# Two transformer layers: the first normalised tile and the first attention operands prepared one stage ahead

## The edit

A buffer set `first` and all twelve gain and shift vectors live for the whole program; the vectors are loaded once in the quantise stage. Each stage ahead of one that normalises now takes the statistics, the reciprocal root and the scaled rows of tile 0 for it: quantise, context keys and values, wide self attention, both cross attentions and the first feed forward. The stage itself skips these steps and transposes tile 0 from the shared buffer. The project stages read the queries, keys and values of attention step 0 back from device memory, into buffers that outlive the stage, ahead of the stores of their tile 6 (of 0 to 7); the narrow one fills the key and value buffers with ones on GpSimd first. Narrow attention then fills two pairs of buffers instead of three.

```diff
@@ -234,6 +234,8 @@
             qh, ql, tmp = sb("quot_hi", [P, K]), sb("quot_lo", [P, K]), sb("tmp", [P, K])
             pt, pb = ps("pt", [2 * K, P]), ps("pb", [P, 2 * K])
             x_in, id_done, v_done, stored = sem("x_in"), sem("id"), sem("v"), sem("st")
+            g_in = sem("g_in")
+            ahead_norm = self.first_buffers(sem)
             w_in = [sem("w_in_" + name) for name, _ in mats]
             ext_t, ends_b = sem("ext_t"), sem("ends_b")
...
@@ -255,11 +257,16 @@
                 for j, (name, rows) in enumerate(mats):
                     sp.dma_start(chunks(w, j), dram_view(ins["L0_xattn_" + name], j)).then_inc(w_in[j], 16)
                 sp.dma_start(x_sb[:, :, :], ins["x"].rearrange("b (k p) d -> p (b k) d", p=P)).then_inc(x_in, 16)
+                for k, (gain, shift) in enumerate(self.norms):
+                    for j, src in enumerate((gain, shift)):
+                        sp.dma_start(self.gains[:, k, j, :], ins[src].rearrange("(c p) -> p c", p=P), allow_slow_non_contiguous=True)\
+                            .then_inc(g_in, 16)
                 for j in now:
                     sp.wait_ge(v_done, STAGES - len(now) + j + 1)
                     sp.dma_start(dram_view(self.wq[mats[j][0]], j), chunks(w, j)).then_inc(stored, 16)
                 sp.wait_ge(stored, 16 * len(now))
                 sp.wait_ge(x_in, 16)
+                sp.wait_ge(g_in, 32 * len(self.norms))
...
@@ -267,6 +274,7 @@
                 pool.wait_ge(id_done, 1)
                 nc.gpsimd.affine_select(out=ident[:, :], in_=ident[:, :], compare_op=ALU.not_equal, fill=1.0,
                                         base=0, pattern=[[-1, P]], channel_multiplier=1).then_inc(id_done, 1)
+                self.first_rstd(pool, ahead_norm)
 
...
@@ -288,6 +296,8 @@
                     dve.wait_ge(w_in[j], 16)
                     step.done(v.tensor_reduce(ext[0:rows, j:j + 1], part(w, j), AX_X, ALU.max))
                     step.done(v.tensor_reduce(ext[0:rows, K + j:K + j + 1], part(w, j), AX_X, ALU.min, negate=True))
+                dve.wait_ge(x_in, 16)
+                self.norm_stats(dve, ahead_norm, x_sb, 0)
                 dve.wait_ge(ext_t, 1)
                 step.done(v.tensor_reduce(top[:, :], pt[:, :], AX_X, ALU.max))
...
@@ -362,6 +372,7 @@
                 turn(lambda w_, n, r, rd, dh, dl, z, d: v.scalar_tensor_tensor(out=n, in0=n, scalar=d, in1=w_, op0=ALU.mult, op1=ALU.subtract))
                 turn(lambda w_, n, r, rd, dh, dl, z, d: v.tensor_tensor(w_, w_, n, ALU.add))
                 assert step.n == STAGES, step.n
+                self.norm_xhat(dve, ahead_norm, x_sb, 0)
 
...
             @block.vector
             def _(dve):
+                self.norm_stats(dve, ahead_norm, x_sb, 0)
                 self.split_vector(dve, S, pieces)
+                self.norm_xhat(dve, ahead_norm, x_sb, 0)
                 for n in range(chunks):
...
-    def norm_load(self, sp, n, g, b):
-        for buf, src in ((n["g"], g), (n["b"], b)):
-            sp.dma_start(buf[:, :], src.rearrange("(c p) -> p c", p=P), allow_slow_non_contiguous=True).then_inc(n["gb_in"], 16)
+    def first_buffers(self, sem):
+
+        n = dict(self.first)
+        n["chain"], n["pool_chain"], n["turned"] = sem("first_chain"), sem("first_pool"), None
+        return n
+
+    def first_rstd(self, pool, n):
+        self.norm_constants(pool, n)
+        self.norm_rstd(pool, n, 0)
+
+    def take_first(self, dve, n):
+
+        dve.sem_inc(n["chain"], self.STATS_STEPS)
+
+    def skip_first(self, pool, n):
+        pool.sem_inc(n["pool_chain"], self.RSTD_STEPS)
 
...
-                ins = self.nc.tensor.transpose(n["tp"][:, c, j * P:(j + 1) * P], n["xhat"][:, j, c * P:(c + 1) * P],
+                rows = self.first["xhat"] if t == 0 else n["xhat"]
+                ins = self.nc.tensor.transpose(n["tp"][:, c, j * P:(j + 1) * P], rows[:, j, c * P:(c + 1) * P],
                                                ident[:, :])
...
@@ -697,12 +727,22 @@
 
             @block.sync
             def _(sp):
-                self.norm_load(sp, n, g, b)
                 for j in range(PIECES):
                     src, c = ((wq, wk, wv)[j * PIECE // L.dim], j * PIECE % L.dim)
                     sp.dma_start(piece(raw, j), src.rearrange("(c p) n -> p c n", p=P)[:, :, c:c + PIECE]).then_inc(w_in[j], 16)
                 for t in range(TILES):
                     bt, par = divmod(t, 2)
+                    if t == TILES - 2:
+                        for k in range(ring):
+                            sp.wait_ge(c_out[k], 16 * use * 2)
+                        for k in range(2):
+                            sp.wait_ge(v_out[k], 16 * (vunits // 2) * 2)
+                        if narrow:
+                            sp.wait_ge(ones_set, 2)
+                            self.narrow_loads(sp, L, 0, step0["q"], step0["k"], step0["v"], q_first, v_first)
+                        else:
+                            self.wide_rows(sp, 0, step0["q"], step0["k"], q_first)
+                            self.wide_values(sp, L, 0, step0["v"], v_first)
                     for kind, c in order_of(t):
                         if kind == "qk":
                             sp.wait_ge(c_ev, t * chunks + c + 1)
@@ -720,6 +760,8 @@
...
                     sp.wait_ge(v_out[k], 16 * (vunits // 2) * TILES)
+                sp.wait_ge(q_first, 16 * 12 if narrow else 32)
+                sp.wait_ge(v_first, 16 * (N // P) if narrow else 16)
...
@@ -729,7 +771,7 @@
                     nc.gpsimd.tensor_tensor(piece(w[1], j), piece(raw, j), piece(w[0], j).bitcast(F32), ALU.subtract).then_inc(w_lo, 1)
 
                 self.norm_constants(pool, n)
-                self.norm_rstd(pool, n, 0)
+                self.skip_first(pool, n)
                 for j in range(3):
                     low(j)
                 self.norm_rstd(pool, n, 1)
@@ -737,6 +779,9 @@
                     low(j)
                 for t in range(2, TILES):
                     self.norm_rstd(pool, n, t)
+                    if narrow and t == 4:
+                        nc.gpsimd.memset(step0["k"][:, :, :].bitcast(F32), 1.0).then_inc(ones_set, 1)
+                        nc.gpsimd.memset(step0["v"][:, :, :, :], 1.0).then_inc(ones_set, 1)
 
...
@@ -748,8 +793,7 @@
                     v.tensor_tensor(n["h"][1][t % 2][:, :, :], n["ht"][:, :, :], n["h"][0][t % 2][:, :, :].bitcast(F32), ALU.subtract)\
                         .then_inc(n["lo_done"], 1)
 
-                self.norm_stats(dve, n, x_sb, 0)
-                self.norm_xhat(dve, n, x_sb, 0)
+                self.take_first(dve, n)
                 self.norm_stats(dve, n, x_sb, 1)
...
@@ -779,7 +823,6 @@
                     a_.activation(n["h"][0][t % 2][:, :, :], n["ht"][:, :, :], ACT.Copy).then_inc(n["hi_done"], 1)
 
                 high(0)
-                act.wait_ge(n["gb_in"], 32)
                 self.norm_scale(act, n, 0)
                 high_rows(0)
                 for j in range(1, PIECES):
...
                 ring.each(pe, step)
 
 
-    def attend_narrow(self, L, x_sb, ident, wo, bo):
+    def narrow_loads(self, sp, L, i, q, k_, v, q_in, v_in):
+        G, HD = L.group, L.hd
+        rows = slice(i * G * HD, (i + 1) * G * HD)
+        for buf, pieces in ((q, (self.q[0], self.q[1], self.q[0])), (k_, (self.k[0], self.k[0], self.k[1]))):
+            for n, src in enumerate(pieces):
+                view = src[rows, :].rearrange("(j r e) t -> r e j t", j=2, r=2)
+                for r in range(2):
+                    row = 64 * r + HD * n
+                    sp.dma_start(buf[row:row + HD, :, :].bitcast(F32), view[r]).then_inc(q_in, 16)
+        view = self.v.rearrange("(r d) -> r d", d=G * HD)[i * N:(i + 1) * N, :].rearrange("(c p) (h d) -> p c h d", p=P, d=HD)
+        for c in range(N // P):
+            sp.dma_start(v[:, c, :, 0:HD], view[:, c, :, :]).then_inc(v_in, 16)
+
+    def attend_narrow(self, L, x_sb, ident, wo, bo, step0):
         nc = self.nc
...
@@ -1266,9 +1322,9 @@
         with ExitStack() as st:
             sb, ps, sem = self.open(st)
             slots_of, two = range(DEPTH), range(2)
-            q = [sb(f"q{k}", [P, 2, N], F32R) for k in slots_of]
-            k_ = [sb(f"k{k}", [P, 2, N], F32R) for k in slots_of]
-            vs = [sb(f"v{k}", [P, KC, G, W]) for k in slots_of]
+            q = [step0["q"]] + [sb(f"q{k}", [P, 2, N], F32R) for k in range(1, DEPTH)]
+            k_ = [step0["k"]] + [sb(f"k{k}", [P, 2, N], F32R) for k in range(1, DEPTH)]
+            vs = [step0["v"]] + [sb(f"v{k}", [P, KC, G, W]) for k in range(1, DEPTH)]
             probs = sb("probs", [P, NP, 2, HALF])
...
@@ -1323,12 +1370,12 @@
                             sp.dma_start(q[slot][row:row + 1, :, :].bitcast(F32).rearrange("o j (q t) -> o (j q) t", t=P),
                                          mm[i % 2][2 * QB * r:2 * QB * (r + 1), x, :]).then_inc(m_in[slot], 16)
 
+                sp.sem_inc(q_in[0], QLOADS)
```

(93 more changed lines are left out.)

62 lines of the change are left out of this document (27 added, 35 removed).

## What the kernel has to compute

```python
h = layer_norm(x, g1, b1)
x = attention(h, h, wq, wk, wv, wo, bo) + x          # self attention, 16 heads
h = layer_norm(x, g2, b2)
x = attention(h, context, wq, wk, wv, wo, bo) + x    # cross attention, 77 keys
h = layer_norm(x, g3, b3)
a, gate = split(h @ w1 + c1)
x = (a * gelu(gate)) @ w2 + c2 + x                   # 256 -> 2 x 1024 -> 256
```

## The kernel as it stood

| what | value |
|---|---|
| time, median of 3 | 4155.46 us |
| profiled execution | 4145.4 us, span 4143.5 us |
| TensorE matmul busy | 3840.2 us, 93% of the span |
| VectorE, ScalarE, GpSimd busy | 65%, 57%, 45% |
| mean granted clock of TensorE | 0.959 of full |
| statistics of one tile of 512 rows (first project stage) | VectorE 55.35 to 57.57 us |
| reciprocal root of that tile | GpSimd 57.73 to 60.41 us |
| scaling of its rows | VectorE 60.45 to 62.74 us |
| last reductions over the weights in the quantise stage | end at 28.45 us; the next step of VectorE at 29.00 us |
| fills of narrow attention's buffers, keys / values | 1.80 us / 0.95 us each, three pairs, from 163.2 us |

### Profiler output for the unedited kernel

The page is one execution under the profiler, slowest core; times in us unless marked ns, Lnnn a source line. Parts: engine busy times, 40 slices in busy tenths (PEclk is TensorE's granted clock), DMA queues, the critical chain, the costliest instruction groups (busy, mean ns, idle before and its releaser), DMA issues. The chain is left out here.

```text
span 4143.5 us, 63013 instructions
## 1 busy us (share of the span) xinstructions
PE 3840.2 (93%) x23695; PEld 2393.1 (58%) x23695; DVE 2706.8 (65%) x4469; ACT 2378.2 (57%) x3310; POOL 1859.0 (45%) x1202
## 2 busy tenths in 40 slices
PE   3799999995989997997999999999999969999899
PEld 2533443433557886885555555555555547777787
DVE  6599999953537654435676666666666537665665
ACT  1477777781543333445777777777777744443332
POOL 1278891001203102004878878878887843222200
PEclk9789999996889998999999999999999979999999
DMA  4745333405622006884222222222222110000100
GB/s 159 187 57 76 63 53 50 46 2 95 110 39 59 18 12 210 306 309 146 77 82 92 77 82 91 79 82 74 90 77 82 47 40 9 3 10 1 43 16 16
DMA packets 314173, 328.15 MB, mean 79 GB/s; under 512 B 129592, under 2 KB 232952, under 8 KB 309520
## 3 DMA queue, kind: packets, MB, share of 16 engines
q1 hardware_dynamic: 311216, 315.17, 28.6%
q0 software_dynamic: 2656, 8.97, 0.8%
HBM read 195.47 MB, written 127.55 MB: 78 GB/s over the span
## 5 line engine op out<-in xcount | busy, mean ns | idle before, releaser
L1814 POOL TENSOR_TENSOR f_sums<-f_sums,f_probs 128x1024 f32<-128x1024 f32 x384 | 916.7, 2387 | 113.8 <-ACT f_probs L1952 75.6
L1831 DVE TENSOR_REDUCE f_mx<-f_s 128x1 f32<-128x512 f32 x992 | 635.0, 682 | 338.5 <-PE f_s L1977 330.7
L1952 ACT ACTIVATE f_probs<-f_st 128x1024 f32<-128x1024 f32 x512 | 520.3, 1016 | 321.7 <-PE f_st L2021 321.3
L1503 ACT ACTIVATE f_probs<-f_st 128x512 f32<-128x512 f32 x1024 | 535.9, 601 | 168.1 <-PE f_st L1561 167.9
L1372 DVE TENSOR_REDUCE f_mx<-f_s 128x1 f32<-128x512 f32 x960 | 600.0, 683 | 30.3 <-PE f_s L1523 7.9
L1920 ACT ACTIVATE f_st<-f_shift 128x1024 f32<-128x1024 f32 x512 | 526.6, 1029 | 23.4 <-DMA f_shift<-shift 7.2
L2037 PE MATMUL f_acc<-f_probs,f_v 128*64 128x512 f32 x2048 | 494.0, 603 | 0.0
L1977 PE MATMUL f_s<-f_k,f_q 64*128 64x512 f32 x2976 | 479.3, 412 | 4.7 <-DVE f_mx L1831 4.7
L1977 PEld LDWEIGHTS f_s<-f_k,f_q 64*128 64x128 f32 x2976 | 268.2, 184 | 245.2 <-DVE f_mx L1831 127.8
L2021 PE MATMUL f_st<-f_q,f_k 64*128 64x512 f32 x3072 | 399.2, 390 | 5.2 <-ACT f_st L1920 5.2
L1561 PE MATMUL f_st<-f_q,f_k 50*128 50x512 f32 x1024 | 332.9, 473 | 6.9 <-ACT f_probs L1503 6.8
(11 more groups left out here) (355 smaller groups left out, 7847.8 us busy)
## 6 DMA issues: line engine op xcount, KB each, us to landing
q<-f_stage SPq DMA_DIRECT2D x80, 512.0 KB, 2.8
k<-f_stage SPq DMA_DIRECT2D x80, 512.0 KB, 2.8
f_q<-q SPq DMA_DIRECT2D x32, 1024.0 KB, 5.0
f_k<-k SPq DMA_DIRECT2D x32, 1024.0 KB, 7.4
f_shift<-shift SPq DMA_DIRECT2D x32, 1024.0 KB, 4.7
v<-f_v_stage SPq DMA_DIRECT2D x64, 256.0 KB, 3.1
f_v<-v SPq DMA_DIRECT2D x32, 512.0 KB, 4.0
f_q<-q SPq DMA_DIRECT2D x96, 128.0 KB, 4.3
```

The lines of the kernel that those rows point to most:

```text
L1503: a_.activation(probs[:, n % NP, e % 2, :], stb[k % 3][:, :], ACT.Exp, scale=L.scale).then_inc(p_ready, 1)
L1814: g_.tensor_tensor(out, out, probs[:, n % NP, :, :], ALU.add).then_inc(sum_done, 1)
L1831: v.tensor_reduce(mx[:, i % 2, c:c + 1], bank[u % 3][:, :], AX_X, ALU.max).then_inc(s_free, 1)
L1952: a_.activation(probs[:, s % NP, :, :], stb[s % 2][:, :, :], ACT.Exp, scale=L.scale).then_inc(p_ready, 1)
```

## Forecast, written ahead of the run

TensorE is busy 93% of the span, so only its waits at stage starts could pay: 33 - 3.5 - 4 + 3 + 7 = 35 us gained, so 4120 us, 80% range 4100 to 4141.

## Timing with the edit

Run time stayed within half a per cent, down by 0.41%.

The changed kernel takes 4141.75 us (median of 15 runs, 4123.63 to 4150.31) against 4156.39 us (15 runs, 4145.25 to 4173.49). The ratio of the times is 0.9959, 95% interval 0.9944 to 0.9975: some 17 us gained (the medians differ by 14.6 us) of the 35 forecast. A second measurement, beside the experiments, gave 0.9904 (0.9872 to 0.9937), which is 40 us. The two profiled executions show no gain at all: 4146.2 us of span after, 4143.5 us before. Later comparisons of times take this into account.

A forecast was written before the change was run, and what follows sets the result against it.

The forecast's parts named there:

- Early tile 0: Stage starts: about 5.5 us saved at two project, two feed forward and wide cross attention, 6 at narrow cross attention: 33 us.
- 3.5 us at quantise: Quantise stage: x lands about 30.2 us, its statistics stand ahead of the step begun at 29.0, giving back 3.5 us.
- early chains: Other stages that prepare tile 0 for the next, whose VectorE has room: 4 us charged for all.
- Loads for narrow attention: Narrow attention starts 13 us sooner; loads occupy the issuing queue about 15 us, TensorE stalls about 10 us: net 3 us.
- Loads for wide attention: Wide attention's start: 12 us of its 14.3 go; 8 us of loading precedes the stores, partly hidden by staging: net 7 us.

## Afterwards

### Why the prediction was wrong

Forecast were 4120 us and a gain of 35 us; measured were 4141.75 us, 0.75 us above the stated range, and 17 us (40 us in a second measurement, 19 to 21 us between runs at the same granted clock). The direction and the place were right: TensorE's idle time at the stage starts was what could be had. Term by term:

- **Early tile 0, forecast 33 us less 4 us, less 3.5 us at quantise.** Each stage was to find its first tile normalised, at 5.5 us gained in five stages and 6 us in narrow cross attention. With this part alone the kernel was 19 us faster than before at equal clock. From the start of a stage to the first matmul behind the transposes it was 13.5, 12.3, 13.5, 14.4 and 12.3 us in the first projection, the first feed forward, the second projection, wide cross attention and the second feed forward; in the changed kernel it is 7.1, 9.7, 8.2, 13.0 and 9.3 us. That is 6.4, 2.6, 5.3, 1.4 and 3.0 us gained, 18.7 in all, where 5.5 us was taken for each. The step that failed is this carrying over of one stage to five: both projections gave about what was forecast (11.7 us of 11), the two feed forwards and wide cross attention 7.0 us of 16.5 us. Only the first projection had been looked at, where the weights are ready 4.7 us before the rows. In wide cross attention ScalarE first splits a query matrix of 1 MB, here in the kernel before and then in the changed one:

```profile
3369.76 1.91 ACT L3086 ACTIVATE f_wq_hi<-f_wraw 128x2048 fp32r<-128x2048 f32 x1 [11.38 <-DMA f_wraw<-L_xattn_attn_wq]
...
3371.78 1.45 ACT L3058 ACTIVATE f_ht<-f_r,f_b,f_g 128x512 f32<-128x512 f32 x2
```

```profile
3374.39 1.91 ACT L3158 ACTIVATE f_wq_hi<-f_wraw 128x2048 fp32r<-128x2048 f32 x1 [9.97 <-DMA f_wraw<-L_xattn_attn_wq]
3376.21 1.43 ACT L3131 ACTIVATE f_ht<-f_r,norm_gains 128x512 f32<-128x512 f32 x2
```

  In the changed kernel its transposes begin 0.2 us into the stage, and ScalarE's scaling of the transposed rows waits for these weights all the same, 7.1 us into the stage; before it was 8.7 us. This could be read in the kernel before: the weights' split ended at 3371.7 us and the scaling began at 3371.78, so little was to be had beyond the 0.9 us of the gain loads that stood ahead of the weights. In the feed forward ScalarE splits a second piece of weights before it rounds the rows to their high part: this piece was split from 1249.79 to 1250.6 us before and from 1263.18 to 1264.0 us in the changed kernel, 10.1 and 7.9 us into the stage. In narrow cross attention 5.4 us were gained at its first shifted scores (6 forecast). The quantise stage gave back 3.8 us (3.5 forecast, by the same mechanism: the statistics wait for x, which lands at 30.6 us). The 4 us charged for the early chains in other stages are about what the trace shows. In wide attention, where GpSimd now also takes the reciprocal root, TensorE's waits for its sums are 12.8 us for 10.5 us (before, then changed):

```profile
PE f_s L2046 <- POOL f_sums L1814: 10.5, 5, 4.3
```

```profile
PE f_s L2108 <- POOL f_sums L1869: 12.8, 5, 5.4
```

  In wide cross attention a wait of 1.5 us for `f_probs` of VectorE stands where the early statistics run (3675.7 us), and the kernel before has none there. That these waits come from the early chains is read from their place; no run left these chains out. Added up, 24.1 us at the starts, less 3.8 us at quantise and less these 4 us, are 16 us. The matmuls in the steady part of the second projection, 389 ns for 394 ns at full clock, make it some 21 us, by a cause that was not tried, and the time at equal clock says 19 us.

- **Loads for narrow attention, forecast a gain of 3 us.** They lose 4 to 6 us: with them taken out alone, the first projection takes 100.4 us instead of 118.9 us and narrow attention starts at 17.9 us instead of 5.5 us. The gain at the start was right (13 forecast, 12.4 measured). The step that failed is the cost in the projection. The stall was called 10 us and put down to the 15 us for which the issuing queue is busy; it is 14.9 us, behind it the granted clock fell to 0.50, and the stage is 18.5 us longer. The queue was busy for 16.2 us indeed, from 139.85 to 156.05 us, but its issuing is the smaller part of the cause. With the value loads (10.4 us of issuing) moved away the stall was still 10.9 us, with the twelve query and key loads moved away instead it was 4.0 us, and with the values moved away and the twelve on another queue and earlier it was 3.4 us. Loads of 128 KB land 1.0 us apart, the stores of tile 6 are behind them in the same queue (with the values moved away they took 9.7 to 11.0 us to land, where 2.8 to 3.0 us is usual), and the two value staging buffers, waiting for their stores, stop ScalarE and then TensorE.

- **Loads for wide attention, forecast 7 us.** About 5 us at equal clock, near the forecast by luck, for both of its parts were too large. Forecast were 12 us gained at the start less 5 us for the stores in the second projection. The start moved by 7.6 us, from 9.0 to 1.4 us: of the wait of 14.3 us some 5 us lay in the projection before and 6.1 us stayed. The second projection takes 293.6 us with the loads and 293.1 us without. Here the loads are three large ones, and a tile of the projection lasts three times as long.

- **The clock.** No step of the forecast named it, and it decides what one profile shows. Over all runs the kernel before was granted 0.947 to 0.958 in the experiments, the changed one 0.952 to 0.962; 0.001 is worth 3.6 us. The gain was 17 us in one measurement and 40 us in the other, and moved to one clock both measurements of the changed kernel come out 19 to 20 us under the kernel before.

The main cause of the measured outcome: the early tile 0 is worth 19 us, not 25.5, because in the two feed forwards and wide cross attention weights and their split stand right behind it; the wide loads add 5 us, and the narrow loads take some 5 us back in a stall of 14.9 us in the projection, where 3 us of gain was forecast. Of the 35 us forecast, some 8 us are missing by the narrow loads, 6.5 us by the early tile and 2 us by the wide loads.

### What to carry to other kernels

In this kernel, removing the wait that ended last gave only the distance to the wait behind it, and that distance is to be read in each stage: it was 6.4 us in one and 1.4 us in another for the same edit. Loads moved ahead of stores in the same queue delayed them by the time the loads took to land more than by their issuing, so many small loads (twelve at 1.0 us each) were dear beside two staging buffers, where three large ones in a slower stage cost 0.5 us. Where the granted clock wanders, compare runs of equal clock, or the lengths of stages in which it did not fall.

### What the runs showed of the hardware

A load of 128 KB into 16 partitions landed 1.0 us after the one before it, some 130 GB/s, while the same stage of the kernel before moved 250 to 300 GB/s in stretches of 5 us with stores of 512 KB. The stores behind the loads in the queue took 9.7 to 11.0 us to land instead of 2.8 to 3.0 us; stores in another queue than the loads took 5.4 to 8.4 us, all but the first, which took 2.9 us.

The granted clock differs between executions of the same instructions. Narrow attention in two kernels that are alike up to its end (without early loads for it, once with and once without those for wide attention) took 796.5 us and 785.9 us, its 4528 matmuls 760.8 us and 749.7 us, at a clock of 0.94 and 0.96. And a stall of TensorE is followed by slow matmuls. These are windows of the changed kernel around the stall in the first projection:

```profile
145.00:150.00 5.00, 2.72 (x18) 2.24 (x16) 0.69 (x1) 0.73 (x2) 0.00 (x0) 1.00 1.05 128
150.00:155.00 5.00, 0.00 (x0) 0.00 (x0) 0.00 (x0) 0.00 (x0) 0.00 (x0) 0.79 1.49 92
155.00:160.00 5.00, 0.00 (x0) 0.00 (x0) 0.00 (x0) 0.10 (x1) 0.00 (x0) 0.50 0.87 230
160.00:165.00 5.00, 2.41 (x6) 1.96 (x7) 1.82 (x2) 2.06 (x4) 0.00 (x0) 0.50 0.79 266
165.00:170.00 5.00, 5.00 (x26) 4.44 (x25) 1.38 (x2) 1.96 (x4) 0.00 (x0) 0.84 0.58 185
```

TensorE had no matmul from 150 to 160 us, the clock went from the upper of its levels, 2.4 GHz (1.00), to the lower, 1.2 GHz (0.50), and was back at the upper one only between 165 and 170 us, after matmuls had begun again. The Trainium skill, "TensorE: Matmul & The Clock Gate", section "What's actually happening", says that the number of slow matmuls at the start of one kernel varies between runs. No run here separates the start; the spread above is that of a stage in the middle of the kernel. Why the clock falls at other moments in each run within a stage that is busy throughout was not tried and stays open.
